# Two of three layer norms in the layers stage: the factor is built in PSUM and VectorE multiplies the stream by it

## Chip, cores and metric

One Trainium2 chip; the kernel runs on one of its cores. The metric is device time in microseconds (us) of one execution. All engines of the core are used: TensorE (PE, with its weight loads as PEld), VectorE (DVE), ScalarE (ACT), GpSimd (POOL) and SyncE (SP), which issues the DMAs.

## What is computed

Eight images of 48 channels and 56 x 56 tokens go through a convolutional NMF block (25 iterations) and then, token by token, through an MLP, linear attention and a feed-forward layer whose products are rounded to 8 bits. The change lies in the layers after the NMF. Cut to these, the reference is:

```python
xl = jnp.transpose(x, (0, 2, 3, 1))
h = layernorm_last(xl, ln2_w, ln2_b)
h = jax.nn.gelu(h @ w1 + b1, approximate=False) @ w2 + b2
x = jnp.transpose(xl + h, (0, 3, 1, 2))
t = _to_tokens(x)
t = t + _L1_attn_ref(_ln_t(t), L1_attn_Wqkv, L1_attn_bqkv, L1_attn_Wff, L1_attn_bff)
t = t + _L1_ffn_ref(_ln_t(t), L1_ffn_W1, L1_ffn_b1, L1_ffn_W2, L1_ffn_b2)
x = _from_tokens(t, x)
```

Each of the three layers begins with a norm over the 48 channels of a token: (v - mean) / sqrt(var + eps). Attention has no softmax, so keys and values can be summed up to one 48 x 48 product per image before any query is used.

## The kernel before

The function nnmf runs first and takes most of the time; the change does not touch it. The function layers then works on pairs of images, four pairs in all. Two images lie beside each other in one tile (rows 0 to 47 and 64 to 111, so 112 rows), and the 3136 tokens are cut into 8 chunks of 392. The stream t holds the tokens of a pair with the mean already taken off (a matmul with a centring matrix does it), so a norm only has to multiply it by 1/sqrt(var + eps).

The work is written out by hand as a software pipeline. A pass has 15 steps (STEPS), and chunk k goes through a stage in the step k + the stage's number: for part A (add, centre, MLP, attention's keys and values) A_ADD, A_CENTRE, A_VAR, A_HIDDEN, A_OUT, A_VAR2, A_KV, A_VK are 0 to 7; for part B (apply attention, feed-forward, restore the means) B_APPLY, B_VAR, B_HIDDEN, B_OUT are 0 to 3. phases runs five passes: pass 0 has part A of pair 0 alone, passes 1 to 3 (a loop) have part A of the next pair beside part B of the one before, pass 4 has part B of the last pair alone. Every engine runs its own list of instructions in the written order; semaphores join the lists. So a step's order on an engine is the order of the if-blocks in that engine's function phase, and an instruction that waits holds back all behind it.

A norm (n is MLP, ATTN or FFN, at A_VAR, A_VAR2 and B_VAR) goes through four engines:

- the square of the stream (ScalarE, for attention GpSimd), then on PE var (L1198): a matmul with ones puts the variance's sum over channels into PSUM bank VAR_BANK + n (MLP 0, attention 1, FFN 2);
- std on ScalarE: Ln (L1109) and Exp (L1112) give std0, a first guess of the factor, and Square (L1115) gives std0_sq;
- layernorm on GpSimd (L1068): scaled = stream x std0;
- normalised on VectorE: L1366 multiplies the variance in PSUM by std0_sq into newton (SBUF), and L1372 gives (1.5/KAPPA - newton) x scaled, which is one Newton step on the guess and the norm's result at once. The result is normed_mlp, normed or quant.

On PE, take makes each user of a PSUM bank wait for the last reader of what stood there before. The variance's banks are shared: keys and values (A_KV, L1277) come in two halves of four matmuls, the first into bank 2 (that of FFN's variance), the second into bank 0 (that of the MLP's):

```python
KV_BANKS = (2, 0)
take(VAR_BANK + n, LN[n]["newton"], c + 1)
take(KV_BANKS[a], S["kv_copied"], 2 * c + a + 1)
```

On VectorE a step of passes 1 to 3 runs in this order: r16 (L1391), t_attn (L1396), result (L1402), FFN's norm, the copy of t out of PSUM (L1409), z (L1415), the cast act8 (L1421, in the page "act<-z"), the MLP's norm, t plus the MLP's output (L1428), the copies of keys and values (L1438), attention's norm. On GpSimd it is scaled for FFN, MLP and attention, x_sum (L1089, the sum that the next chunk starts from) and attention's square (L1073). On PE: FFN's var, B_OUT (L1215), MLP's var, B_APPLY (L1224), B_HIDDEN (L1234), attention's var, restore (L1243), A_CENTRE (L1250), A_VK (L1257), A_OUT (L1266), A_KV (L1277), A_HIDDEN (L1287).

Of the kernel before, what the change touches and what calls it, by code (L numbers as in the profile page):

```python
# [8 lines left out]
ALU = mybir.AluOpType  # L9
AX = mybir.AxisListType  # L10

IMAGES, CHANNELS, SIDE = 8, 48, 56
# [813 lines left out]
WIDE = SECOND + CHANNELS  # L826
# [23 lines left out]
def layers(nc, x_dram, h_dram, out_dram, P):  # L850

    with ExitStack() as ctx:
# [15 lines left out]
        std0_sq = sb("std0_sq", [WIDE, 3, 2, CHUNK])  # L868
        scaled = sb("scaled", [WIDE, 3, 2, CHUNK])
        newton = sb("std_newton", [WIDE, 3, 2, CHUNK])  # L870
        normed_mlp = sb("normed_mlp", [WIDE, 2, CHUNK])
# [90 lines left out]
        with nc.Block() as block:  # L962
# [62 lines left out]
            def _(pool):  # L1025
# [38 lines left out]
                def layernorm(n, task, stream):  # L1064

                    k, c, b = task
                    pool.wait_ge(LN[n]["std0"], c + 1)
                    pool.tensor_tensor(scaled[:, n, b], stream[0:WIDE, k], std0[:, n, b], ALU.mult).then_inc(LN[n]["scaled"], 1)  # L1068

# [5 lines left out]
                def phase(pair_a, pair_b):  # L1075
                    for step in range(STEPS):
                        if task := chunk(step, B_VAR, pair_b):
                            layernorm(FFN, task, t_attn)
                        if task := chunk(step, A_VAR, pair_a):
                            layernorm(MLP, task, t)  # L1080
                        if task := chunk(step, A_VAR2, pair_a):
                            layernorm(ATTN, task, t)
                        if task := chunk(step, A_ADD, pair_a):
# [73 lines left out]
            def _(pe):  # L1157
# [26 lines left out]
                def phase(pair_a, pair_b):  # L1184
# [8 lines left out]
                    def var(n, task):  # L1193

                        k, c, b = task
                        pe.wait_ge(LN[n]["square"], c + 1)
                        take(VAR_BANK + n, LN[n]["newton"], c + 1)
                        pe.matmul(psum[0:WIDE, VAR_BANK + n, 0:CHUNK], pair_ones[:], square[:, n, b], start=True, stop=True)\  # L1198
                            .then_inc(LN[n]["var"], 1)
# [100 lines left out]
            def _(dve):  # L1300
# [58 lines left out]

                def normalised(n, task, out):  # L1360

                    k, c, b = task
                    dve.wait_ge(LN[n]["std0_sq"], c + 1)
                    if k >= 2:
                        dve.wait_ge(LN[n]["normed"], c - 1)
                    dve.scalar_tensor_tensor(newton[:, n, b], psum[0:WIDE, VAR_BANK + n, 0:CHUNK], CHANNELS * EPS_LN,  # L1366
                                             std0_sq[:, n, b], ALU.add, ALU.mult).then_inc(LN[n]["newton"], 1)
                    if n == FFN:
                        dve.wait_ge(prepared, PREPARED)
                    dve.wait_ge(LN[n]["newton"], c + 1)  # L1370
                    dve.wait_ge(LN[n]["scaled"], c + 1)
                    dve.scalar_tensor_tensor(out, newton[:, n, b], 1.5 / KAPPA, scaled[:, n, b], ALU.subtract, ALU.mult,  # L1372
                                             reverse0=True, saturate=False if n == FFN else None).then_inc(LN[n]["normed"], 1)

# [6 lines left out]
                def phase(pair_a, pair_b):  # L1381
                    for step in range(STEPS):
# [21 lines left out]
                        if task := chunk(step, B_VAR, pair_b):  # L1404
                            normalised(FFN, task, quant[:, task[2]])
                        if task := chunk(step, A_CENTRE, pair_a):
# [15 lines left out]
                        if task := chunk(step, A_VAR, pair_a):  # L1422
                            normalised(MLP, task, normed_mlp[:, task[2]])
                        if task := chunk(step, A_OUT, pair_a):
# [14 lines left out]
                        if task := chunk(step, A_VAR2, pair_a):  # L1439
                            normalised(ATTN, task, normed[:, task[0]])  # L1440
                    if pair_a is not None:
# [47 lines left out]
```

## Time and profile before

| | |
|---|---|
| median of 3 runs | 3469.07 us (3468.99 to 3469.62) |
| the profiled execution | 3468.55 us, its span 3466.8 us |
| busy in the span | PE 3217.2 us (93%), VectorE 2922.3 (84%), ScalarE 1966.2 (57%), GpSimd 1749.2 (50%) |
| layers stage | from 2930.87 us of the span (first x_sum) to 3458 us |
| its passes | 0: 2932 to 3024; 1: to 3143; 2: to 3262; 3: to 3381.5; 4: to the end |

In the trace all times are from the span's start. A row of the timeline gives an instruction's start and its duration, and in brackets how long its engine had stood idle before it and what it waited for. Groups of instructions give the busy time in total, the mean duration, and the idle time before them. Two instructions of one VectorE list can overlap by some 0.1 us in the timeline, as one drains while the next begins.

### The profile page before, as it was taken

How to read it: one execution, taken by the hardware profiler on the slowest of the kernel's cores; microseconds unless marked ns; L12 is line 12 of the kernel's file. 1: busy time of each engine (PE TensorE's matmuls, PEld its weight loads, DVE VectorE, ACT ScalarE, POOL GpSimd, SP SyncE). 2: the span in 40 equal slices, each digit the busy share in tenths (PEclk: the TensorE clock that was granted, in tenths of full speed). 3: DMA queues.
4: the chain of work that ended last, by engine and by line, in shares of the span. 5: the costliest groups of instructions: out<-in, count | busy, mean ns of one | idle time of the engine just before them, and what ended most of it. 6: DMA issues, size and time to landing. Idle time of an engine off the chain costs nothing. (4 is left out here: it accounts for less than half of the span.)

```text
span 3466.8 us, 46686 instructions
## 1 busy us (share of the span) xinstructions
PE 3217.2 (93%) x16286; PEld 2638.8 (76%) x16286; DVE 2922.3 (84%) x3230; ACT 1966.2 (57%) x2430; POOL 1749.2 (50%) x810
## 2 busy tenths in 40 slices
PE   5748999999999999999999999999999994888886
PEld 3437888888888888888888888888888883544452
DVE  3956999999999999999999999999999996476663
ACT  3414555555555555555555555555555552797783
POOL 4644555555555555555555555555555553333330
PEclk8878999999999999999999999999999997999995
DMA  5000111111111111111111111111111114110200
GB/s 118 10 14 11 20 18 19 19 18 19 19 18 20 19 19 20 18 19 19 18 19 19 18 19 19 18 19 19 19 19 18 20 31 76 28 29 14 42 14 14
DMA packets 88109, 80.73 MB, mean 23 GB/s; under 512 B 43063, under 2 KB 86911, under 8 KB 86911
## 3 DMA queue, kind: packets, MB, share of 16 engines
q1 hardware_dynamic: 79806, 79.77, 14.8%
q10 hardware_dynamic: 8256, 0.38, 0.2%
q8 instruction: 25, 0.41, 0.0%
q14 instruction: 22, 0.17, 0.0%
HBM read 19.85 MB, written 14.49 MB: 10 GB/s over the span
## 5 line engine op out<-in xcount | busy, mean ns | idle before, releaser
L783 POOL TENSOR_TENSOR h_lo<-h,h_hi 120x1568 fp32r<-120x1568 f32 x192 | 635.3, 3309 | 1171.7 <-DVE group_sum L733 1143.0
L666 ACT ACTIVATE rinv<-banks,bias 96x784 f32<-96x784 f32 x384 | 350.7, 913 | 1113.0 <-PE banks L109 1095.4
L109 PE MATMUL banks<-ratio_hi,taps_hi 120*96 120x392 f32 x2412 | 844.4, 350 | 18.3 <-DVE ratio_lo L561 8.4
L109 PE MATMUL banks<-ratio_lo,taps_hi 120*96 120x392 f32 x2412 | 842.6, 349 | 0.0
L109 PE MATMUL banks<-ratio_hi,taps_lo 120*96 120x392 f32 x2412 | 840.4, 348 | 0.0
L109 PE MATMUL banks<-h_hi,taps_hi 120*96 120x392 f32 x2304 | 801.5, 348 | 22.9 <-POOL h_lo L783 13.1
L109 PE MATMUL banks<-h_hi,taps_lo 120*96 120x392 f32 x2304 | 800.5, 347 | 0.0
L109 PE MATMUL banks<-h_lo,taps_hi 120*96 120x392 f32 x2304 | 798.8, 347 | 0.0
L793 POOL TENSOR_TENSOR ratio_lo<-ratio,ratio_hi 120x1568 fp32r<-120x1568 f32 x192 | 633.7, 3300 | 0.6 <-ACT ratio_hi L702 0.6
L763 DVE TENSOR_TENSOR h<-h,snorm 96x1568 f32<-96x1568 f32 x192 | 568.2, 2959 | 0.1
L714 DVE SCALAR_TENSOR_TENSOR banks<-banks,rinv 96x784 f32<-96x784 f32 x384 | 374.4, 975 | 182.2 <-ACT rinv L669 182.2
L109 PEld LDWEIGHTS banks<-ratio_hi,taps_hi 120*96 120x96 f32 x2412 | 394.5, 164 | 92.6 <-issue 13.0
L109 PEld LDWEIGHTS banks<-ratio_lo,taps_hi 120*96 120x96 f32 x2412 | 394.3, 163 | 53.0
L109 PEld LDWEIGHTS banks<-ratio_hi,taps_lo 120*96 120x96 f32 x2412 | 395.6, 164 | 49.9 <-issue 0.5
L109 PEld LDWEIGHTS banks<-h_hi,taps_hi 120*96 120x96 f32 x2304 | 374.6, 163 | 73.6 <-issue 24.1
L109 PEld LDWEIGHTS banks<-h_lo,taps_hi 120*96 120x96 f32 x2304 | 375.0, 163 | 50.8
L109 PEld LDWEIGHTS banks<-h_hi,taps_lo 120*96 120x96 f32 x2304 | 375.5, 163 | 49.5
L717 DVE SCALAR_TENSOR_TENSOR banks<-banks,rinv 96x784 f32<-96x784 f32 x384 | 375.6, 978 | 13.2
L758 DVE TENSOR_TENSOR h<-banks,h 96x784 f32<-96x784 f32 x384 | 353.4, 958 | 4.6 <-PE banks L109 4.5
L752 DVE TENSOR_TENSOR ratio<-banks,xn 96x784 f32<-96x784 f32 x384 | 353.3, 959 | 0.0
L669 ACT ACTIVATE rinv<-rinv 96x784 f32<-96x784 f32 x384 | 330.1, 860 | 12.2
L680 ACT ACTIVATE h_hi<-h 120x1568 fp32r<-120x1568 f32 x192 | 288.0, 1500 | 7.0 <-PEq L184 7.0
(202 smaller groups left out, 3629.9 us busy)
## 6 DMA issues: line engine op xcount, KB each, us to landing
ratio<-ratio SPq DMA_DIRECT2D x400, 63.0 KB
h<-h SPq DMA_DIRECT2D x384, 63.0 KB
xn<-x_scratch SPq DMA_DIRECT2D x32, 147.0 KB
h_scratch<-h SPq DMA_DIRECT2D x64, 73.5 KB
x_in<-in_x SPq DMA_DIRECT2D x8, 588.0 KB, 9.5
h_in<-h_scratch SPq DMA_DIRECT2D x8, 588.0 KB, 13.1
out<-result SPq DMA_DIRECT2D x8, 588.0 KB, 6.4
x_scratch<-in_x SPq DMA_DIRECT2D x8, 294.0 KB, 6.2
```

The source lines that it names most:

```text
L109: last = pe.matmul(out, T[taps][:, kind, t, :], v[:, g * BLOCKS:(g + 1) * BLOCKS, at:at + SIDE], start=(n == 0), stop=(n == 3 * TAPS - 1))
L666: act.activation(half(rinv, k), bank_half(RECON, k), ACT.Ln, bias=bias[:, 1:2])\
L669: act.activation(half(rinv, k), half(rinv, k), ACT.Exp, scale=-1.0).then_inc(S["rinv_ready"], 1)
L680: act.activation(h_hi[:, n % 2, :, 1:1 + SIDE], rows_of(h[:, n]), ACT.Copy).then_inc(S["h_hi_ready"], 1)
L714: dve.scalar_tensor_tensor(bank_half(RECON, k), bank_half(RECON, k), EPS_NMF, half(rinv, k), ALU.add, ALU.mult).then_inc(S["product_ready" ...
L717: dve.scalar_tensor_tensor(bank_half(RECON, k), bank_half(RECON, k), 2.0, half(rinv, k), ALU.subtract, ALU.mult, reverse0=True).then_inc(S ...
L752: dve.tensor_tensor(half(ratio[0:CORE, n % 2], k), bank_half(RECON, k), half(xn[:, n], k), ALU.mult)\
L758: dve.tensor_tensor(half(h[0:CORE, n], k), bank_half(UPDATE, k), half(h[0:CORE, n], k), ALU.mult)\
L763: dve.tensor_tensor(h[0:CORE, n], h[0:CORE, n], snorm[:].unsqueeze(1).to_broadcast([CORE, GROUPS, BW]), ALU.mult).then_inc(S["h_ready"], 1)
L783: pool.tensor_tensor(h_lo[:, n % 2, :, 1:1 + SIDE], rows_of(h[:, n]), h_hi[:, n % 2, :, 1:1 + SIDE].bitcast(F32), ALU.subtract).then_inc(S ...
L793: pool.tensor_tensor(ratio_lo[:, n % 2, :, 1:1 + SIDE], rows_of(ratio[:, n % 2]), ratio_hi[:, n % 2, :, 1:1 + SIDE].bitcast(F32), ALU.subt ...
```

## The change

FFN's norm stays as it was, product on GpSimd included. For the MLP's and attention's norms GpSimd's product is left out. VectorE now writes the product of variance and std0_sq back into the variance's PSUM bank, then (1.5/KAPPA - that) x std0 into the same bank, and a third instruction multiplies the stream by this factor. The bank is therefore read until the norm is ready, and take lets PE write the bank again only after "normed" in place of "newton"; this holds for all three norms, as the line is shared. VectorE's wait for the result of two chunks ago goes, and the tiles scaled and newton shrink to FFN's part.

```diff
--- before.py
+++ after.py
@@ -866,8 +866,8 @@
         square = sb("square", [FULL, 3, 2, CHUNK])
         std0 = sb("std0", [WIDE, 3, 2, CHUNK])
         std0_sq = sb("std0_sq", [WIDE, 3, 2, CHUNK])
-        scaled = sb("scaled", [WIDE, 3, 2, CHUNK])
-        newton = sb("std_newton", [WIDE, 3, 2, CHUNK])
+        scaled = sb("scaled", [WIDE, 2, CHUNK])
+        newton = sb("std_newton", [WIDE, 2, CHUNK])
         normed_mlp = sb("normed_mlp", [WIDE, 2, CHUNK])
         normed = sb("normed", [WIDE, CHUNKS, CHUNK])
         quant = sb("quant", [WIDE, 2, CHUNK], FP8)
@@ -1065,7 +1065,7 @@
 
                     k, c, b = task
                     pool.wait_ge(LN[n]["std0"], c + 1)
-                    pool.tensor_tensor(scaled[:, n, b], stream[0:WIDE, k], std0[:, n, b], ALU.mult).then_inc(LN[n]["scaled"], 1)
+                    pool.tensor_tensor(scaled[:, b], stream[0:WIDE, k], std0[:, n, b], ALU.mult).then_inc(LN[n]["scaled"], 1)
 
                 def squared(n, task, stream, ready):
                     k, c, b = task
@@ -1076,10 +1076,6 @@
                     for step in range(STEPS):
                         if task := chunk(step, B_VAR, pair_b):
                             layernorm(FFN, task, t_attn)
-                        if task := chunk(step, A_VAR, pair_a):
-                            layernorm(MLP, task, t)
-                        if task := chunk(step, A_VAR2, pair_a):
-                            layernorm(ATTN, task, t)
                         if task := chunk(step, A_ADD, pair_a):
                             k, c, b = task
                             if k == 0:
@@ -1194,7 +1190,7 @@
 
                         k, c, b = task
                         pe.wait_ge(LN[n]["square"], c + 1)
-                        take(VAR_BANK + n, LN[n]["newton"], c + 1)
+                        take(VAR_BANK + n, LN[n]["normed"], c + 1)
                         pe.matmul(psum[0:WIDE, VAR_BANK + n, 0:CHUNK], pair_ones[:], square[:, n, b], start=True, stop=True)\
                             .then_inc(LN[n]["var"], 1)
 
@@ -1357,20 +1353,27 @@
                             .then_inc(prepared, 1)
                     dve.wait_ge(prepared, PREPARED)
 
-                def normalised(n, task, out):
+                def normalised(n, task, out, stream):
 
                     k, c, b = task
+                    variance = psum[0:WIDE, VAR_BANK + n, 0:CHUNK]
                     dve.wait_ge(LN[n]["std0_sq"], c + 1)
-                    if k >= 2:
-                        dve.wait_ge(LN[n]["normed"], c - 1)
-                    dve.scalar_tensor_tensor(newton[:, n, b], psum[0:WIDE, VAR_BANK + n, 0:CHUNK], CHANNELS * EPS_LN,
-                                             std0_sq[:, n, b], ALU.add, ALU.mult).then_inc(LN[n]["newton"], 1)
                     if n == FFN:
+                        dve.scalar_tensor_tensor(newton[:, b], variance, CHANNELS * EPS_LN, std0_sq[:, n, b],
+                                                 ALU.add, ALU.mult).then_inc(LN[n]["newton"], 1)
                         dve.wait_ge(prepared, PREPARED)
+                        dve.wait_ge(LN[n]["newton"], c + 1)
+                        dve.wait_ge(LN[n]["scaled"], c + 1)
+                        dve.scalar_tensor_tensor(out, newton[:, b], 1.5 / KAPPA, scaled[:, b], ALU.subtract, ALU.mult,
+                                                 reverse0=True, saturate=False).then_inc(LN[n]["normed"], 1)
+                        return
+                    dve.scalar_tensor_tensor(variance, variance, CHANNELS * EPS_LN, std0_sq[:, n, b], ALU.add, ALU.mult)\
+                        .then_inc(LN[n]["newton"], 1)
                     dve.wait_ge(LN[n]["newton"], c + 1)
+                    dve.scalar_tensor_tensor(variance, variance, 1.5 / KAPPA, std0[:, n, b], ALU.subtract, ALU.mult,
+                                             reverse0=True).then_inc(LN[n]["scaled"], 1)
                     dve.wait_ge(LN[n]["scaled"], c + 1)
-                    dve.scalar_tensor_tensor(out, newton[:, n, b], 1.5 / KAPPA, scaled[:, n, b], ALU.subtract, ALU.mult,
-                                             reverse0=True, saturate=False if n == FFN else None).then_inc(LN[n]["normed"], 1)
+                    dve.tensor_tensor(out, variance, stream[0:WIDE, k], ALU.mult).then_inc(LN[n]["normed"], 1)
 
 
                 dve.memset(x_in[32:SECOND], 0.0).then_inc(gap_zero, 1)
@@ -1402,7 +1405,7 @@
                             dve.tensor_tensor(result[:, :, k, :], by_block(psum[0:WIDE, OUT_BANK, 0:CHUNK]), by_block(r16[:, b]),
                                               ALU.add).then_inc(S["f_added"], 1)
                         if task := chunk(step, B_VAR, pair_b):
-                            normalised(FFN, task, quant[:, task[2]])
+                            normalised(FFN, task, quant[:, task[2]], t_attn)
                         if task := chunk(step, A_CENTRE, pair_a):
                             k, c, b = task
                             dve.wait_ge(S["centred"], c + 1)
@@ -1420,7 +1423,7 @@
                             dve.wait_ge(S["f_z16"], c + 1)
                             dve.tensor_copy(act8[:, b], z16[:, b], saturate=False).then_inc(S["f_act"], 1)
                         if task := chunk(step, A_VAR, pair_a):
-                            normalised(MLP, task, normed_mlp[:, task[2]])
+                            normalised(MLP, task, normed_mlp[:, task[2]], t)
                         if task := chunk(step, A_OUT, pair_a):
 
                             k, c, b = task
@@ -1437,7 +1440,7 @@
                                 out = keys_values[:, b, 2 * a:2 * a + 2].rearrange("p j i e -> p j (i e)")
                                 dve.tensor_tensor(out, sums, both, ALU.add).then_inc(S["kv_copied"], 1)
                         if task := chunk(step, A_VAR2, pair_a):
-                            normalised(ATTN, task, normed[:, task[0]])
+                            normalised(ATTN, task, normed[:, task[0]], t)
                     if pair_a is not None:
 
                         if pair_b is None:
```

How this moves instructions, at the places that the prediction speaks of. In the rows, banks is PSUM, std is std0, std_sq is std0_sq; after the change line numbers are lower by 4 on PE and higher by 3 on the later lines of VectorE.

PE, passes 1 to 3, from centring to the MLP's first matmul in a full step (before, then the change):

```order
L1250 MATMUL banks<-x_sum,centring 114x392 [waits f_added,x_added]
L1257 MATMUL banks<-keys_values 112x112 [waits kv_copied]
L1257 MATMUL banks<-keys_values 112x112 x3
L1266 MATMUL banks<-act,w 114x392 [waits t_ready,gelu2]
L1266 MATMUL banks<-act,w 114x392 x2
L1277 MATMUL banks<-w_kv,normed 98x224 [waits ffn_newton,attn_normed]
L1277 MATMUL banks<-w_kv,normed 98x224
L1277 MATMUL banks<-w_kv,normed 98x224 [waits mlp_newton]
L1277 MATMUL banks<-w_kv,normed 98x224
L1287 MATMUL banks<-normed_mlp,w 128x392 [waits f_y16,mlp_normed]
```

```order
L1262 MATMUL banks<-act,w 114x392 x2
L1273 MATMUL banks<-w_kv,normed 98x224 [waits ffn_normed,attn_normed]
L1273 MATMUL banks<-w_kv,normed 98x224
L1273 MATMUL banks<-w_kv,normed 98x224 [waits mlp_normed]
L1273 MATMUL banks<-w_kv,normed 98x224
L1283 MATMUL banks<-normed_mlp,w 128x392 [waits f_y16,mlp_normed]
```

No matmul moves; the first half of keys and values waits for FFN's result, the second half for the MLP's result of the same step, each where it waited for newton.

VectorE, passes 1 to 3, around the MLP's norm in a full step (before, then the change); attention's norm, later in the step, changes alike:

```order
L1409 COPY t<-banks 114x392 [waits centred]
L1415 TENSOR_SCALAR z<-y,cols 128x392 [waits f_y16]
L1415 TENSOR_SCALAR z<-y,cols 128x392 x2
L1421 CAST act<-z 128x1176 [waits f_z16,prepared]
L1366 SCALAR_TENSOR_TENSOR std_newton<-banks,std_sq 112x392 [waits mlp_normed,mlp_std0_sq]
L1372 SCALAR_TENSOR_TENSOR normed_mlp<-std_newton,scaled 112x392 [waits mlp_scaled,mlp_newton]
L1428 SCALAR_TENSOR_TENSOR t<-banks,cols,t 114x392 [waits mlp]
```

```order
L1424 CAST act<-z 128x1176 [waits f_z16,prepared]
L1370 SCALAR_TENSOR_TENSOR banks<-banks,std_sq 112x392 [waits mlp_std0_sq]
L1373 SCALAR_TENSOR_TENSOR banks<-banks,std 112x392 [waits mlp_newton]
L1376 TENSOR_TENSOR normed_mlp<-banks,t 112x392 [waits mlp_scaled]
L1431 SCALAR_TENSOR_TENSOR t<-banks,cols,t 114x392 [waits mlp]
```

Two instructions became three, of which two write PSUM; mlp_scaled is now VectorE's own semaphore, set by the second of the three, and no wait for GpSimd is left in these two norms.

GpSimd, passes 1 to 3, a full step from FFN's product to attention's square (before, then the change):

```order
L1068 TENSOR_TENSOR scaled<-t_attn,std 112x392 [waits ffn_std0]
L1067 REGISTER_ALU
L1068 TENSOR_TENSOR scaled<-t,std 112x392 [waits mlp_std0]
L1068 TENSOR_TENSOR scaled<-t,std 112x392 [waits attn_std0]
L1089 TENSOR_TENSOR x_sum<-x_in,h_in 112x392 [waits centred]
L1073 TENSOR_TENSOR square<-t 114x392 [waits mlp_added]
```

```order
L1068 TENSOR_TENSOR scaled<-t_attn,std 112x392 [waits ffn_std0]
L1084 REGISTER_ALU
L1085 TENSOR_TENSOR x_sum<-x_in,h_in 112x392 [waits centred]
L1073 TENSOR_TENSOR square<-t 114x392 [waits mlp_added]
L1067 REGISTER_ALU
```

x_sum stood behind the MLP's and attention's products and their waits; it now follows FFN's product directly, and its own wait is for a chunk centred in the step before.

## Rows read from the trace of the kernel before

**Rows 1.** Windows of pass 1: busy time of each engine, instruction counts, PE clock.

```profile
3024.00:3143.00 119.00, 102.40 (x376) 57.09 (x376) 77.64 (x140) 94.98 (x145) 41.21 (x40) 0.96 0.17 31
```

**Rows 2.** VectorE groups by form, pass 1: busy us, mean ns | idle before.

```profile
L1421 DVE CAST act<-z 128x1176 fp8e5<-128x1176 f16 x8 | 9.4, 1171 | 0.8
L1372 DVE SCALAR_TENSOR_TENSOR normed_mlp<-std_newton,scaled 112x392 f32<-112x392 f32 x8 | 9.2, 1150 | 1.5 <-POOL scaled L1068 1.3
```

**Rows 3.** Timeline, end of the NMF stage: start us, us, engine.

```profile
2882.76 0.56 DVE L739 SCALAR_TENSOR_TENSOR banks<-banks,sinv 96x392 f32<-96x392 f32 x1
...
2883.36 0.56 DVE L744 SCALAR_TENSOR_TENSOR snorm<-banks,sinv 96x392 f32<-96x392 f32 x1
```

**Rows 4.** Waits of PE, layers stage: us in total, times, longest us.

```profile
PE banks L1198 <- DVE std_newton L1366: 11.4, 10, 1.3
...
PE banks L1266 <- DVE t L1409: 10.9, 15, 0.8
```

**Rows 5.** Timeline of pass 1, step 7 (what depends on the MLP norm).

```profile
3088.28 1.01 POOL L1068 TENSOR_TENSOR scaled<-t_attn,std 112x392 f32<-112x392 f32 x1 [4.27 <-ACT std L1112]
...
3089.59 0.57 DVE L1372 SCALAR_TENSOR_TENSOR quant<-std_newton,scaled 112x392 fp8e5<-112x392 f32 x1
...
3091.47 1.63 DVE L1421 CAST act<-z 128x1176 fp8e5<-128x1176 f16 x1
...
3092.85 1.77 PE L1277 MATMUL banks<-w_kv,normed 112*98 112x224 f32 x8
...
3093.01 0.55 DVE L1366 SCALAR_TENSOR_TENSOR std_newton<-banks,std_sq 112x392 f32<-112x392 f32 x1
...
3093.62 0.63 PEld L1277 LDWEIGHTS banks<-w_kv,normed 112*98 112x98 f32 x4 [0.22 <-DVE std_newton L1366]
```

**Rows 6.** Timeline of pass 1, steps 1 and 2 (GpSimd beside VectorE).

```profile
3031.14 1.01 POOL L1089 TENSOR_TENSOR x_sum<-x_in,h_in 112x392 f32<-112x392 f32 x1
3031.34 1.24 DVE L1372 SCALAR_TENSOR_TENSOR quant<-std_newton,scaled 112x392 fp8e5<-112x392 f32 x1
3032.26 3.08 PE L1198 MATMUL banks<-square,pair_ones 114*112 114x392 f32 x4
```

**Rows 7.** Timeline of pass 1, steps 2 and 3 (first two MLP chunks).

```profile
3040.29 0.57 DVE L1366 SCALAR_TENSOR_TENSOR std_newton<-banks,std_sq 112x392 f32<-112x392 f32 x1
...
3041.00 0.88 PE L1198 MATMUL banks<-square,pair_ones 114*112 114x392 f32 x2
```

**Rows 8.** Timeline of pass 1, step 9 (last MLP chunk).

```profile
3113.40 0.77 DVE L1421 CAST act<-z 128x1176 fp8e5<-128x1176 f16 x1
...
3114.20 0.57 DVE L1366 SCALAR_TENSOR_TENSOR std_newton<-banks,std_sq 112x392 f32<-112x392 f32 x1
...
3114.75 1.68 PE L1277 MATMUL banks<-w_kv,normed 112*98 112x224 f32 x8
```

**Rows 9.** Timeline of pass 1, steps 10 to 12 (attention's last chunks).

```profile
3125.45 0.56 DVE L1366 SCALAR_TENSOR_TENSOR std_newton<-banks,std_sq 112x392 f32<-112x392 f32 x1
...
3126.68 0.82 PE L1198 MATMUL banks<-square,pair_ones 114*112 114x392 f32 x2
...
3132.36 0.56 DVE L1366 SCALAR_TENSOR_TENSOR std_newton<-banks,std_sq 112x392 f32<-112x392 f32 x1
...
3133.07 0.88 PE L1198 MATMUL banks<-square,pair_ones 114*112 114x392 f32 x2 [1.28 <-DVE std_newton L1366]
```

**Rows 10.** Timeline of pass 0, steps 7 and 9.

```profile
2980.43 0.57 DVE L1366 SCALAR_TENSOR_TENSOR std_newton<-banks,std_sq 112x392 f32<-112x392 f32 x1 [1.19 <-ACT std_sq L1115]
...
2981.43 1.68 PE L1277 MATMUL banks<-w_kv,normed 112*98 112x224 f32 x8
...
2997.27 0.57 DVE L1366 SCALAR_TENSOR_TENSOR std_newton<-banks,std_sq 112x392 f32<-112x392 f32 x1 [4.01 <-ACT std_sq L1115]
2997.42 1.68 PE L1277 MATMUL banks<-w_kv,normed 112*98 112x224 f32 x8
```

**Rows 11.** Timeline of pass 4, one step, PE.

```profile
3414.11 1.20 PE L1215 MATMUL banks<-act,f 128*112 128x392 fp8e5 x3 [0.57 <-issue]
```

## The prediction, made before the changed kernel was run

> **What bounds the kernel now.** I read the page first, then the windows of the layers stage, then PE's waits, then the timeline of single steps. The NMF before 2932 us is untouched, so only the five passes matter. In the windows of pass 1, PE is busy 102.4 of 119.0 us, ScalarE 95.0, VectorE 77.6, GpSimd 41.2 [rows 1]. That is a pipeline of engines that run in a fixed order; what a change is worth shows in the places where PE, the fullest, stands and waits. The list of PE's waits names VectorE twice where this change acts: the variance matmuls wait for newton 10 times, and A_OUT waits for the copy of t 15 times, up to 0.8 us each [rows 4]. PE's order does not change, so a step becomes longer by what PE must wait beyond the moment at which it would have come to the matmul anyway. I go through the steps of a pass (s0 to s14) for such places.
>
> **Prices.** The old norm on VectorE is two instructions, newton (0.55 us in [rows 5]) and the product [rows 2]. The new one is three. The trace has the first two forms already: in the NMF, a product of bank and SBUF written back to the bank and the next instruction that reads it start 0.60 us apart, 0.56 us each, on 392 elements [rows 3]. So newton to factor to product is 0.60 + 0.60 + 0.56 = 1.76 us. The third, bank x SBUF to SBUF, is taken as 0.56 us too: newton has the same operands and takes 0.55 [rows 5]; nothing else in the trace speaks for more or less, as neither form stretches beside GpSimd. PE reacted 0.06 us after newton's end (3093.01 + 0.55, then the load at 3093.62 [rows 5]). Hence "the norm is ready for PE" comes **1.82 us after newton's start**; newton alone was ready after 0.62, so where PE waited for newton directly it now waits 1.20 us more. The Trainium skill (VectorE: DVE Perf Modes, section on the TRN2 errata) puts the fixed part of a VectorE instruction at 120 cycles when it reads PSUM and 58 from SBUF, 0.065 us apart at its 0.96 GHz; that speaks against feeding the product from PSUM. Here newton from PSUM takes 0.55 us and the SBUF-fed quant 0.57 us undisturbed [rows 5], so the trace shows no such difference; by the page some 40 norms on the path would cost 2.6 us more, an estimate.
>
> **What the change takes away.** GpSimd's 64 products go. VectorE instructions that read only SBUF stretch while GpSimd works: the cast act8 takes 1.17 us on average and 1.63 us beside a product, but 0.77 us in s9, where no product runs; normed_mlp averages 1.15 us [rows 2, 5, 8]. After the change the cast runs alone (0.77 us) and the new product reads one SBUF tile only. The MLP's norm on VectorE is then 1.76 us long against 0.59 + 1.15 = 1.74 us before: no gain there. The cast gains about 0.4 us per chunk, 0.86 in s7.
>
> **What it moves.** x_sum on GpSimd now directly follows FFN's product. In s7 that product ends at 3088.28 + 1.01 = 3089.29, x_sum (1.01 us, [rows 6]) then lasts to 3090.30, and quant, which starts at 3089.59 [rows 5], lies right on it. What that does is seen in s1 already: quant beside x_sum takes 1.24 us and ends 0.43 us after x_sum does (3032.15, 3032.58) [rows 6]. So quant would end at 3090.73 instead of 3090.16: **+0.57 us** in s4 to s7, where FFN's product comes that late; in s2 and s3 x_sum is over before quant begins. The copy of t stands behind quant, and A_OUT waits for it [rows 4].
>
> **The sum, passes 1 to 3**, per pass, in us of PE:
> - s2: FFN's variance waits for quant's end (3032.58 + 0.06) in place of newton; it began at 3032.26 [rows 6]: +0.4.
> - s3: the MLP's second variance began at 3041.00; the first chunk's norm is ready at 3040.29 + 1.82 = 3042.11 [rows 7]: +1.1. B_APPLY, B_HIDDEN and ScalarE's next step queue behind it.
> - s4, s5: the copy of t late by 0.57 each: +1.1.
> - s6, s7: the second half of keys and values now waits for the MLP's norm of the same step. In s7 the cast starts 0.57 later (3092.04) and takes 0.77; newton starts 0.09 before its end, as now (3091.47 + 1.63 - 3093.01), at 3092.72; the norm is ready at 3094.54; the load stood at 3093.62 [rows 5]: +0.92, twice: +1.8.
> - s8 (no x_sum): the same without the 0.57 gives +0.35; s9 is dearer, so I take +0.55.
> - s9: newton starts at 3114.20, behind ScalarE; ready at 3116.02. PE would come to the second half 0.55 us after the first (the load of s7 without its 0.22 us of waiting), at 3115.30 [rows 5, 8]: +0.7.
> - s11: attention's variance began at 3126.68, the norm before it is ready at 3125.45 + 1.82 = 3127.27 [rows 9]: +0.6.
> - s12: the last variance waited for newton directly (1.28 us idle): +1.2 [rows 9].
> - s13: the last chunk's norm is itself on the path to its keys and values: +0.6, the added instruction.
>
> Together 8.05 us; three passes: **24.2 us**.
>
> Pass 0 has no part B and no collision with quant. In s7 the norm is ready at 2980.43 + 1.82 = 2982.25 against 2981.43 + 0.55 = 2981.98, +0.27, taken for s6 to s8; in s9 2999.09 against 2997.97, +1.1 [rows 10]; s11 to s13 as above, +2.4: **4.3 us**. Pass 4 keeps its norm, but its variance waits for quant, 0.62 us later. PE stands idle 0.57 us before the next B_OUT [rows 11], which takes this up to 0.05 us; six steps: **0.3 us**, bounds 0 and 6 x 0.62 = 3.7.
>
> Sum: 24.2 + 4.3 + 0.3 = 28.8 us on 3468.55 us, the profiled execution: 3497.4. The median of the runs is 0.5 us above that execution; I give **3498 us**, +0.8%. About 0.2%, 7 us, is what a measurement of this kernel can tell from no change.
>
> **Rivals.**
> - *Same sums, but no collision with quant* (GpSimd starts x_sum later, or VectorE gets in first). Then s4 and s5 fall to 0, s6 and s7 to 0.35 each: 2.3 us less per pass, 3491 us. Against it: s1 shows the collision, and in the trace GpSimd starts its next instruction as soon as it may.
> - *The waits inside a step are absorbed*, and only those remain that nothing covers: s3 and s11 to s13, (1.1 + 2.4) x 3 + 2.4 = 12.9 us, 3481 us; with s3 and half of the ends covered too, 3474 us, no change. For it: ScalarE and VectorE have idle time. Against: PE has little.
> - *Faster: VectorE's relief decides.* If the cast, not the variance's bank, set the time at which a step goes on, each chunk of passes 1 to 3 would gain the cast's 1.17 - 0.77 = 0.4 us, 24 x 0.4 = 9.6 us: 3459 us. This decides where the new norm is ready before PE comes to the second half of keys and values: in s7 newton would have to start before 3093.40 - 1.82 = 3091.58 us, and the cast alone ends at 3092.24 at the earliest. So it could hold only in steps without keys and values. [...]
> - *PE's clock.* The granted clock is 0.96 on the mean of pass 1 [rows 1]; if the longer waits at the pass ends let it fall earlier there, groups of matmuls of the sizes met there (1.68 us and 0.88 us in [rows 8, 9]) would double, 2.6 us per pass end; I take 2, four times: 3506 us. For it: PE stands still longest there, at 1.28 us [rows 9]. Against: that stretch grows by 1.2 us only.
> - *The change does nothing* is excluded: the instruction lists show the third instruction and the later waits.
>
> **How the numbers follow.** Forecast as summed 50%, without the collision 17%, the clock 14%, the absorbed case 12% (5 points of it as no change), the faster rival 7%. Slower by over 0.2% is then 0.88, within 0.2% 0.05, faster 0.07. The range goes from the absorbed case, 3481, to the clock rival with pass 4's bound, 3506 + 3.4: 3510. It leaves out the faster and the unchanged case and the far tail.
>
> **What would show it.** Right: in PE's waits, the second half of keys and values and the variance matmuls wait for VectorE's third instruction (L1376), in s6 to s9 and once per pass end by about 2.5 us; the cast at 0.77 us throughout; quant about 1.1 us in s4 to s7; passes 1 to 3 each about 127 us instead of 119, pass 0 about 96 instead of 92, pass 4 as now. Wrong: a new instruction far from 0.56 us, quant at 0.57 us everywhere (then the first rival), or a pass length that stays at 119 us although the waits appear, which would mean that another engine had slack to give.

## Result, and the profile after

The changed kernel took 3521.82 us (median; 3518.93 to 3525.34) against 3469.03 us: ratio 1.0154, 95% interval 1.0136 to 1.0171. It is slower, as forecast, but by 52.8 us where 28.8 were forecast, and outside the range of 3481 to 3510. The profiled execution took 3518.93 us, its span 3517.2.

The passes of the changed kernel, from the first B_APPLY of a pass to that of the next (pass 0 from its first centring), as windows. Columns: stretch, us; busy us (count) of PE, PE's loads, VectorE, ScalarE, GpSimd; granted clock; DMA share; GB/s.

```profile
2930.30:3029.57 99.27, 80.31 (x293) 47.52 (x293) 51.81 (x119) 66.20 (x97) 14.50 (x16) 0.89 0.16 25
3029.57:3164.14 134.57, 112.62 (x374) 62.44 (x374) 80.23 (x156) 95.37 (x145) 22.64 (x24) 0.87 0.15 27
3164.14:3300.79 136.65, 114.20 (x374) 63.32 (x374) 80.13 (x156) 95.36 (x145) 22.62 (x24) 0.86 0.16 26
3300.79:3432.71 131.92, 109.02 (x374) 59.48 (x374) 80.33 (x156) 95.36 (x145) 21.67 (x23) 0.91 0.04 9
```

Pass 0 was 92.92 us before, passes 1 to 3 118.92, 119.10 and 119.26: +6.35, +15.65, +17.55 and +12.66; pass 4, to the end of its last result, did not move (76.06 to 76.01). PE has the same matmuls as before (374 instructions in pass 1; [rows 1] counts 376), but in pass 1 it is busy 10 us longer with them, at a granted clock of 0.87 instead of 0.96. That is the first sign that not all of the loss is waiting.

PE's waits in the layers stage of the changed kernel (us in total, times, longest):

```profile
PE banks L1262 <- DVE t L1412: 16.8, 18, 1.3
...
PE banks L1194 <- DVE normed L1376: 12.6, 9, 2.5
PE banks L1194 <- DVE quant L1367: 12.1, 9, 1.9
...
PE banks L1194 <- DVE normed_mlp L1376: 7.1, 8, 1.4
...
PE banks L1273 <- DVE normed_mlp L1376: 3.8, 12, 0.7
```

All four kinds of wait that the prediction named are here: the variance matmuls wait for the finished norm, once per pass end by 2.5 us, FFN's variance waits for quant, the second half of keys and values waits for the MLP's norm, and A_OUT waits 16.8 us for the copy of t, 10.9 before [rows 4]. Of the 12.1 us for quant, 11.4 lie in pass 4, whose length did not change.

VectorE's groups over the layers stage (busy us, mean ns):

```profile
L1373 DVE SCALAR_TENSOR_TENSOR banks<-banks,std 112x392 f32<-112x392 f32 x64 | 36.8, 574 | 2.2
L1370 DVE SCALAR_TENSOR_TENSOR banks<-banks,std_sq 112x392 f32<-112x392 f32 x64 | 36.3, 568 | 11.5 <-ACT std_sq L1111 11.4
L1367 DVE SCALAR_TENSOR_TENSOR quant<-std_newton,scaled 112x392 fp8e5<-112x392 f32 x32 | 26.5, 827 | 3.0
...
L1424 DVE CAST act<-z 128x1176 fp8e5<-128x1176 f16 x32 | 24.7, 773 | 3.3
...
L1376 DVE TENSOR_TENSOR normed_mlp<-banks,t 112x392 f32<-112x392 f32 x32 | 18.1, 566 | 1.1
```

The prices hold: 568, 574 and 566 ns for 0.56 us, the cast 773 ns on the mean, and quant's mean is longer (827 ns for 631).

Where PE's work itself became longer is seen in the timeline of its instructions (start us, us, the idle time before in brackets). First s3, s4 and s5 of pass 1:

```profile
3047.01 1.01 PE L1194 MATMUL banks<-square,pair_ones 114*112 114x392 f32 x2 [1.14 <-DVE normed_mlp L1376]
3047.81 1.51 PE L1220 MATMUL banks<-normed,mix 112*114 112x392 f32 x2
...
3063.16 2.20 PE L1262 MATMUL banks<-act,w 128*114 128x392 f32 x6 [1.26 <-DVE t L1412]
...
3072.64 1.02 POOL L1085 TENSOR_TENSOR x_sum<-x_in,h_in 112x392 f32<-112x392 f32 x1
...
3072.99 1.08 DVE L1367 SCALAR_TENSOR_TENSOR quant<-std_newton,scaled 112x392 fp8e5<-112x392 f32 x1
...
3074.00 0.55 DVE L1412 COPY t<-banks 114x392 f32<-114x392 f32 x1
...
3074.70 3.90 PE L1262 MATMUL banks<-act,w 128*114 128x392 f32 x6 [1.25 <-DVE t L1412]
```

quant lies on x_sum and takes 1.08 us, the copy of t comes behind it, and A_OUT waits 1.25 us instead of some 0.75. In s4 its six matmuls then take 2.20 us; in s5, behind the same wait, 3.90, and in s6 3.58. In s3, B_APPLY behind a wait of 1.14 us takes 1.51 us, where 0.82 is its time at the full clock. These are the two levels of TensorE's clock, 2.4 and 1.2 GHz: the window from s5's B_APPLY to that of s6 shows a granted clock of 0.87, the one before it 1.00.

Then the end of pass 1:

```profile
3144.21 1.68 PE L1273 MATMUL banks<-w_kv,normed 112*98 112x224 f32 x8
3148.39 0.88 PE L1194 MATMUL banks<-square,pair_ones 114*112 114x392 f32 x2 [2.50 <-DVE normed L1376]
3149.11 0.95 PE L1253 MATMUL banks<-keys_values 98*112 98x112 f32 x8
3149.89 3.04 PE L1273 MATMUL banks<-w_kv,normed 112*98 112x224 f32 x8
3153.65 1.83 PE L1253 MATMUL banks<-keys_values 98*112 98x112 f32 x8 [0.72 <-DVE keys_values L1441]
3155.41 3.30 PE L1273 MATMUL banks<-w_kv,normed 112*98 112x224 f32 x8
```

Behind the wait of 2.50 us (1.28 before, [rows 9]) the same eight matmuls go from 1.68 to 3.04 and 3.30 us, and the rest of the pass runs at 1.2 GHz. From this variance to the next pass's first product it is 15.75 us; before it was 10.80 (3133.07 to 3143.87). At the end of pass 2 it is 17.31 us. At the end of pass 3 it is 11.41 us, behind the same wait of 2.50 us: there the clock did not fall.

### The profile page after: what moved, and what is told of

Read it like the earlier page. It is cut to its first block and busy times, and to the rows that moved or that the text cites. A ratio compares the mean times of both kernels' runs of the same rounds, so it can differ in the third digit from the quotient of the medians.

```text
span 3517.2 us, 46550 instructions
## 1 busy us (share of the span) xinstructions
PE 3247.9 (92%) x16286; PEld 2645.1 (75%) x16286; DVE 2936.0 (83%) x3294; ACT 1967.5 (56%) x2430; POOL 1678.1 (48%) x746
```

## Experiments

My theory after the result: the bank held until the norm is ready makes PE wait, the collision of x_sum with quant adds to it, and the clock that falls behind the longer waits doubles what the waits cost. Rivals: the waits alone cost more than I summed, or VectorE's third instruction is what is dear. Each run below was timed beside the kernel before, in 3 rounds (the fifth in 5). Only the kernels with fill compute anything besides the reference's work, small products that nothing reads; none leaves work out.

**First: x_sum ahead of FFN's product on GpSimd** (changed kernel otherwise).

```diff
                 def phase(pair_a, pair_b):
                     for step in range(STEPS):
-                        if task := chunk(step, B_VAR, pair_b):
-                            layernorm(FFN, task, t_attn)
                         if task := chunk(step, A_ADD, pair_a):
...
+                        if task := chunk(step, B_VAR, pair_b):
+                            layernorm(FFN, task, t_attn)
```

> The changed kernel with one block moved: GpSimd does x_sum ahead of FFN's product in each step. Theory (the sum of waits was right, and the other half of the loss is TensorE's clock, which falls to 1.2 GHz after the longer waits): quant is 0.57 us again instead of 1.1, A_OUT's wait for t goes from 1.25 back to 0.75 us, the steps s5 and s6 run at a granted clock of 1.00 instead of 0.87; some 4.5 us less per pass of the loop, about 3508 us. Rival (the clock has no part in it, something else in the step costs): only the 2.3 us per pass of the collision come back, 3515 us, and the clock of the passes stays at 0.87.

Measured 3500.03 us (3493.76 to 3506.74), ratio 1.0094 (1.0077 to 1.0111): 21.8 us of the loss are gone, more than expected. Its timeline, s5 and the end of pass 1:

```profile
3071.99 0.57 DVE L1367 SCALAR_TENSOR_TENSOR quant<-std_newton,scaled 112x392 fp8e5<-112x392 f32 x1
...
3073.21 2.20 PE L1262 MATMUL banks<-act,w 128*114 128x392 f32 x6 [0.75 <-DVE t L1412]
...
3143.56 0.88 PE L1194 MATMUL banks<-square,pair_ones 114*112 114x392 f32 x2 [2.50 <-DVE normed L1376]
3144.28 0.95 PE L1253 MATMUL banks<-keys_values 98*112 98x112 f32 x8
3145.07 1.68 PE L1273 MATMUL banks<-w_kv,normed 112*98 112x224 f32 x8
```

quant takes 0.57 us again, A_OUT waits 0.75 and takes 2.20. At the pass end the wait of 2.50 us is the same as in the changed kernel, yet here the clock stayed: 1.68 us, and 11.42 us to the next pass instead of 15.75. So 4.3 us of this pass end are the clock, and 0.6 (11.42 - 10.80) the longer path. It also shows that the fall is not fixed by the last wait alone; the spread of 13 us among four executions fits a fall that comes in some passes only. That, and why the clock stayed here, is not shown. The clock makes the gain larger than the collision: between the profiled executions of the changed kernel and of this one, s3 to s7 of the three passes, where the collision lies, lose 11.1 us, and the four pass ends, whose wait the edit does not touch, 11.9 us (45.6 instead of 57.5).

**Second: the bank freed at newton.** The three VectorE instructions stay, but newton and factor go to SBUF, into a tile with a slot for each norm.

```diff
-                        take(VAR_BANK + n, LN[n]["normed"], c + 1)
+                        take(VAR_BANK + n, LN[n]["newton"], c + 1)
...
-                    dve.scalar_tensor_tensor(variance, variance, 1.5 / KAPPA, std0[:, n, b], ALU.subtract, ALU.mult,
+                    dve.scalar_tensor_tensor(newton[:, n, b], newton[:, n, b], 1.5 / KAPPA, std0[:, n, b], ALU.subtract, ALU.mult,
...
-                    dve.tensor_tensor(out, variance, stream[0:WIDE, k], ALU.mult).then_inc(LN[n]["normed"], 1)
+                    dve.tensor_tensor(out, newton[:, n, b], stream[0:WIDE, k], ALU.mult).then_inc(LN[n]["normed"], 1)
```

> The changed kernel, but newton and factor are written to SBUF, so that the variance's bank is free after the first of VectorE's three instructions, as before the change; GpSimd's product stays left out. Theory (the holding of the bank is the cost, with the slow clock behind it): the waits of the variance matmuls and of the second half of keys and values go, the clock stays up at the pass ends; what remains is the collision of quant with x_sum and 0.6 us per pass end, 3480 to 3490 us. Rival (the third VectorE instruction itself is the cost): above 3505 us.

Measured 3486.55 us (3483.72 to 3487.88), ratio 1.0046 (1.0030 to 1.0063): 35.3 us are gone with VectorE's work unchanged, so the third instruction is not what is dear. PE's waits in this run:

```profile
PE banks L1262 <- DVE t L1412: 17.4, 18, 1.4
...
PE banks L1194 <- DVE std_newton L1370: 6.0, 7, 1.3
```

No variance waits for a norm any more; the wait for the copy of t is as in the changed kernel, and so is the clock in s5 and s6 of pass 1 (0.87 and 0.88). Most of the rest is the collision with the slow clock behind it: s3 to s7 is 4.2 us longer per pass than before (48.10, 48.14 and 48.10 us). The run frees FFN's bank too, which FFN's norm does not read after newton; what holding that one bank costs was not run by itself.

**Third: PE kept busy in the waits** of the changed kernel, by products into columns that nobody reads.

```diff
+                    def fill(times, bank):
+                        for _ in range(times):
+                            pe.matmul(psum[0:WIDE, bank, 344:456], pair_ones[:], pair_ones[:], start=True, stop=True)
...
+                        if pair_b is not None and n == MLP and k == 1:
+                            fill(4, VK_BANK)
+                        if n == ATTN and k == CHUNKS - 1:
+                            fill(9, H_BANK)
...
+                            if pair_b is not None and k < 3:
+                                fill(4, VK_BANK)
```

> The changed kernel with extra matmuls on PE whose result nobody reads, put where PE waits longest: 4 ahead of the second MLP variance, 4 ahead of A_OUT in s4 to s6, 9 ahead of attention's last variance of a pass. Theory (slow clock after waits): the pass ends run at a granted clock of 1.00 instead of 0.50 to 0.66 and s3, s5, s6 at 1.00 instead of 0.84 to 0.88, passes 1 to 3 come to about 127 us, the whole to 3498 to 3505 us although PE has more to do. Rival (the loss is in the waits alone): no gain, 3522 us or more.

Measured 3503.55 us (3500.88 to 3508.31), ratio 1.0098 (1.0081 to 1.0115): 18.3 us faster than the changed kernel, with every dependence as it was and 25 small products more per pass. s5 and the pass end of pass 1:

```profile
3075.91 0.95 PE L1191 MATMUL banks<-pair_ones 114*112 114x112 f32 x8
3077.23 2.23 PE L1272 MATMUL banks<-act,w 128*114 128x392 f32 x6 [0.37 <-DVE t L1422]
...
3145.82 2.02 PE L1191 MATMUL banks<-pair_ones 114*112 114x112 f32 x18
3148.10 0.91 PE L1202 MATMUL banks<-square,pair_ones 114*112 114x392 f32 x2 [0.26 <-DVE normed L1386]
```

The copy of t comes just as late, but A_OUT takes 2.23 us instead of 3.90. The clock is a cost of its own. The fill does not hold it everywhere: the ends of passes 2 and 3 still take 13.71 and 13.61 us, 11.45 in pass 1.

**Fourth: the kernel before with one word changed**, so that the bank is held until the norm is ready.

```diff
-                        take(VAR_BANK + n, LN[n]["newton"], c + 1)
+                        take(VAR_BANK + n, LN[n]["normed"], c + 1)
```

> The kernel before with one word changed: PE may write a variance bank again only after normed in place of newton; norms and GpSimd's products are as before. Theory (holding the bank is the cost): the norm of the MLP ends 1.2 to 1.95 us after newton, so s3 and s6 to s9 lose 0.5 to 1.5 us each and the pass end 0.6, some 7 us per pass before the clock, 3490 to 3505 us with it. Rival (the third instruction and the missing GpSimd product are the cost): at most 3473 us.

Measured 3502.56 us (3501.99 to 3503.37), ratio 1.0095 (1.0078 to 1.0112): +34.3 us without any change to VectorE or GpSimd. Its waits:

```profile
PE banks L1266 <- DVE t L1409: 10.9, 15, 0.8
PE banks L1277 <- DVE normed_mlp L1372: 10.8, 10, 1.3
...
PE banks L1198 <- DVE normed L1372: 7.5, 4, 1.9
```

The wait for t is the one of before, as no x_sum has moved. The matmuls that wait for norms are those of the change, but the waits are of other lengths, as the bank is held through the old norm: the second half of keys and values waits 10.8 us for 3.8, a pass's last variance 1.9 for 2.5. Granted clock of its passes 1 to 3: 0.93, 0.93, 0.94.

**Fifth: first and second together.** Both edits as above.

> The change's three VectorE instructions and no product on GpSimd, but the factor in SBUF, so that the bank of the variance comes free at the Newton step as before, and GpSimd makes the sum of both inputs ahead of FFN's product. Theory (what the change costs is the bank held until the product, and the collision of the sum with VectorE's FFN product; VectorE's one instruction more per norm costs next to nothing): both causes are gone, and only the product at each pass's end, 0.6 us later, and the second halves of keys and values, some tenths, stay: 3468 to 3478 us, TensorE waiting for the copy of t 0.8 us at most and for normed never in a variance. Rival (VectorE's 24 instructions more per pass cost time wherever the bank is freed, as the second run's rest of 18 us over before would have it): 3480 us or more.

Measured 3476.66 us (3469.89 to 3479.77), ratio 1.0020 (1.0011 to 1.0029): 45.2 of the 52.8 us are gone. The first two runs' gains, 21.8 and 35.3, make 57.1; they overlap, as the ends of passes 1 to 3 ran at the full clock in the profiles of both (11.42 and 11.40 us), and that gain is in both numbers. With the bank free, moving x_sum is worth 9.9 us (3486.55 - 3476.66). The last products of pass 1:

```profile
3133.95 0.88 PE L1194 MATMUL banks<-square,pair_ones 114*112 114x392 f32 x2 [1.28 <-DVE std_newton L1370]
3134.67 0.95 PE L1253 MATMUL banks<-keys_values 98*112 98x112 f32 x8
3135.84 1.75 PE L1273 MATMUL banks<-w_kv,normed 112*98 112x224 f32 x8 [0.22 <-DVE normed L1376]
```

0.22 and then 0.71 us of waiting for the last two norms make 11.86 us to the next pass, 1.06 more than before. In the profiled execution (3471.40 us) the pass ends are all that is left; the executions of 3474 us and more have a mean clock of 0.957 to 0.959, those under 3473 one of 0.960 or more. The theory holds, at the upper end of what it gave.

**Sixth: the kernel before, with PE kept busy where its clock is low.** This tests the clock on the other kernel, and may beat both.

```diff
+                        if n == FFN and (pair_a is None or k < 2):
+                            fill(3 if k == 1 and pair_a is not None else 5)
                         pe.wait_ge(LN[n]["square"], c + 1)
...
+                            if pair_a is None:
+                                fill(3)
                             pe.wait_ge(S["f_act"], c + 1)
```

> The kernel before, with small products that nobody reads put on TensorE where it waits at low clock: five ahead of the first FFN variance of a pass and three ahead of the second, and in pass 4 five ahead of every variance and three ahead of every output. Each takes some 0.22 us at full clock, as in the third run (18 instructions in 2.02 us). Theory (what TensorE does just before decides the granted clock, and the work itself then takes half the time): in the first steps of passes 1 to 3 the rows of 1.5 to 1.66 us become 0.9, up to 4 us per pass, and in pass 4 a step of 9.2 us falls to about 7: 3440 to 3460 us, granted clock over 0.8 in pass 4. Rival (these stretches are bound by the chains over ScalarE and VectorE, or the clock stays): 3465 to 3480 us.

Measured 3453.25 us (3450.73 to 3457.30), ratio 0.9958 (0.9942 to 0.9973): faster than both. A step of pass 4, whole, as a window of this kernel:

```profile
3400.08:3407.28 7.20, 5.48 (x28) 3.30 (x29) 4.03 (x10) 3.59 (x7) 1.01 (x1) 1.00 0.00 0
```

and of the kernel before, where the row of [rows 11] lies in the step ahead:

```profile
3415.89:3425.10 9.21, 6.84 (x12) 2.29 (x12) 4.02 (x10) 3.69 (x7) 1.01 (x1) 0.50 0.00 1
```

The other engines' work is the same; PE has 16 matmul instructions more and the step is 2.01 us shorter, at a clock of 1.00 for 0.50. Pass 4 as a whole took 63.23 us at a granted clock of 0.91, 76.06 at 0.56 before: 12.8 of the 15.6 us between the two profiled executions. Passes 1 to 3 gained less than expected (118.84, 117.30 and 119.35 us): only their first steps had been at the low clock, and it fell in other places. In s0 and s3 of pass 3 it fell again, and in s4 of pass 1 it fell behind the usual wait for the copy of t:

```profile
3052.76 3.77 PE L1274 MATMUL banks<-act,w 128*114 128x392 f32 x6 [0.76 <-DVE t L1417]
```

**Seventh: the change, filled at the pass end alone** (the nine products of the third run).

> The change, with nine small products that nobody reads ahead of attention's last variance alone, in its wait of 2.50 us. Theory (at the end of a pass it is the clock's fall behind this wait that costs: from the last variance to the next pass's first product 15.75 us in pass 1 of the changed kernel, 11.42 us in the first run, where the same wait was there and the clock stayed): 4.3 us in each pass in which the clock fell, two or three of the three in a run: 3508 to 3517 us. Rival (the end of the pass is longer because of the wait alone, or the steps s3, s5 and s6 hold all of the clock's price): 3519 us or more.

Measured 3511.95 us (3507.58 to 3512.98), ratio 1.0122 (1.0107 to 1.0138): 9.9 us less than the changed kernel, of the third run's 18.3. The remaining 8.4 fit its fills in s3 to s6: s3 to s7 takes 49.69, 49.24 and 48.54 us here, as in the changed kernel (49.25, 48.51 and 49.74), and 45.2 in the third run. From the last variance to the next pass it is 11.45 us in passes 1 and 3; in pass 2 the clock fell all the same (13.60).

**Eighth: fifth and sixth together.**

> The fifth run's kernel (the change's three VectorE instructions without GpSimd's product, bank freed at the Newton step, sum of the inputs first) with the sixth run's unread products at the start of passes 1 to 3 and in pass 4. Theory (the fifth run is over before only by about 1 us per pass at the end of each pass, where the last keys and values wait 0.2 and 0.7 us for normed, and by the clock in some executions; VectorE's 40 us of fewer GpSimd products buy nothing, since nothing waited for GpSimd): 3454 to 3464 us, that is the sixth run's 3453 and some us more. Rival (once TensorE keeps its clock, GpSimd's relief is worth time): below 3450 us.

Measured 3461.95 us (3457.86 to 3465.29), ratio 0.9980 (0.9970 to 0.9990), 8.7 us over the sixth run, as the fifth was 8.5 over before. The rival falls: no gain from GpSimd's relief shows. In its profile pass 1 ends 12.22 us after its last variance (10.80 before), the clock falls in those last waits, and the next pass's first product takes 1.65 us, where it takes 0.92 in the sixth run.

## Why the prediction was wrong in size

Pass 1 in four stretches, from PE's starts of B_APPLY in s0, s3 and s7, the last variance, and the next pass's first product (us):

| stretch | before | after | more | forecast for it | third run |
|---|---|---|---|---|---|
| s0 to s3 | 16.77 | 18.24 | 1.47 | 1.5 | 19.59 |
| s3 to s7 | 43.98 | 49.25 | 5.27 | 2.0 | 45.19 |
| s7 to the last variance | 47.37 | 51.33 | 3.96 | 3.95 | 51.24 |
| to the next pass | 10.80 | 15.75 | 4.95 | 0.6 | 11.45 |
| pass | 118.92 | 134.57 | 15.65 | 8.05 | 127.47 |

- **What bounds, and the sign.** Right: PE is the engine whose waits decide, and GpSimd's and VectorE's relief does not. The rival "faster" (VectorE's relief decides) falls: the cast did fall to 0.77 us, as it said, and in the fifth and eighth runs no gain shows from it. (That no product runs beside the cast in s9 was misread: one starts 0.29 us after it, at 3113.69, and the cast took 0.77 us all the same.) The Trainium skill (SBUF — State Buffer, Who interferes with whom) says that a VectorE instruction with at most one SBUF input, outside the modes that use two ports, does not contend with GpSimd. The new product hardly tests this, as only 1 of 64 ran beside a GpSimd instruction; the factor agrees, as it took 0.57 us in all five places beside one, and 0.75 to 0.83 in the five of the second run, where it reads two tiles in SBUF (in pass 1, 3079.77 and 3075.64).
- **Prices.** Right to 0.02 us. The dearer fixed part that the Trainium skill (VectorE: DVE Perf Modes, section on the TRN2 errata) gives for reading PSUM would have shown as a factor that is dearer from the bank than from SBUF. The measurement decides against it here: 0.57 us from the bank, and 0.57 us from SBUF in the second run in the 59 of 64 cases with no GpSimd instruction beside it.
- **The collision of quant with x_sum.** Right as a mechanism: quant 1.08 us for 1.1, A_OUT's wait +0.5 for +0.57. The rival without it (3491 us) falls.
- **The sum of the waits.** In pass 1, s0 to s3 and s7 to the last variance came to within 0.03 us, and s7 from its B_APPLY to the MLP's first matmul to 0.86 for 0.92 (3085.70 to 3094.46 before, 3097.06 to 3106.68 after). Between s3 and s7 the waits alone are worth less than my 2.0: in the third run, where the clock holds, B_APPLY to B_APPLY grew by 0.34 in s4 and 0.02 in s5 for 0.57 each (in s5 PE had waited 0.32 us for ScalarE's copy o further on anyway), and by 0.88 in s6 for 0.92. So in s4 and s5 the later copy of t was absorbed in part.
- **The step that failed: the sum at a constant clock.** I put every group of matmuls at its old duration. The rows of after show them at 1.2 GHz behind the longer waits in s3, s5 and s6 of pass 1 and at its end: 49.25 - 45.19 = 4.1 and 15.75 - 11.45 = 4.3 us per pass, against the third run, where the clock stays in both (what that run is longer in s0 to s3 lies in the first step, 4.37 us for 3.63, and in the third, 8.38 for 7.76). That is 8.4 of pass 1's 15.65; without it the pass would stand at about 126 us, near the forecast's 127. The clock was one of my rivals, but placed at pass ends alone, at 2 us each, with 14%: the place in s3 to s6 was missing, and the price of the pass end was half of the measured 4.3, as I doubled two groups where all to the end of the pass doubled. My argument against it, that the stretch grows by only 1.2 us, is refuted by the ends of passes 0 to 2. The kernel before had shown the price: four variance matmuls in 3.08 us in [rows 6], where two take 0.82 or 0.88 in [rows 7] and [rows 9], and in s0 of pass 1 a wait of 1.28 us, as long as the one that I called the longest, with 1.65 us behind it:

```profile
3027.14 1.65 PE L1198 MATMUL banks<-square,pair_ones 114*112 114x392 f32 x2 [1.28 <-ACT square L1103]
```

- **Passes 2 and 3.** There s3 to s7 took 48.51 and 49.74 us (45.20 and 45.19 in the third run) and the pass ends 17.31 and 11.41. Counted against some 45.2 us for s3 to s7 and 11.42 for a pass end at the full clock (first run), the clock has about 22 of the three passes' 45.9 us. About 24 are left for the waits, where I had summed 24.2. That agreement is closer than its parts: the waits in s3 to s7 came to about 1.3 us for 2.0, and s0 to s3 grew by 2.47 and 2.23 us in passes 2 and 3 for 1.5.
- **Pass 0**: +6.35 for 4.3. Its last variance waits 2.50 us too, and the products behind it take 1.28, 1.70 and 2.27 us instead of 0.88, 0.95 and 1.68: 2.26 of the 6.35 us lie behind this variance, where I had 0.6. **Pass 4**: no change for 0.3.

Over the kernel, the added waits come from the bank and from the collision: freeing the bank gives back 35.3 us (second run), and moving x_sum on top of that 9.9 (fifth). Holding the bank slows the kernel before by 34.3 us (fourth), there through its own norm, and x_sum moved alone gives 21.8 (first), about half of it at pass ends where the clock stayed. These numbers have the clock in them: it is no third cause beside the two, as it fell behind waits that they made longer, and filling the waits returned 18.3 us (third), with clocks of 0.95, 0.93 and 0.92 in passes 1 to 3, so not all of it. What stays open: which waits are followed by a fall. In the changed kernel A_OUT waited 1.26 us in s4 without one in pass 1 and with one in pass 2. 2.50 us at the pass end were followed by one in passes 0 to 2, by none in pass 3 and by none at the four pass ends of the first run's profile; there 1.06 us in s3 were followed by one in each pass. The sixth run has one behind 0.76 us. So the length of the wait alone does not decide.

## What to carry to other kernels

When an edit saves an instruction or a tile by keeping a PSUM bank in use longer, look at who writes that bank next: the wait of that matmul, not the engine's busy time, is the price. Where TensorE is the bound, price an added wait twice, once as time and once as the matmuls behind it at half the clock, and give the second its own end of the range at every place where a wait grows, not only at the longest. And read the granted clock by stretch before tuning anything else: here, unread products in existing waits made the kernel before 14.9 us faster, while the rearranged norm was slower than the old one with such products (eighth run against sixth) and without them.

## What the hardware showed that I had not expected

Waits of 1.14, 1.25 and 2.50 us, in a pass in which PE is busy for 112.62 of 134.57 us, were followed by matmuls at 1.2 GHz: six of 2.20 us in all took 3.90. Behind waits as long in other passes the clock stayed. The Trainium skill (TensorE: Matmul & The Clock Gate, section "A second HAM failure mode: psum-queue depth-cycling") tells of a kernel whose clock swings between both levels because PE stands idle for short moments between its groups of matmuls; the rows here agree, with the granted clock at 0.84 to 0.88 in such windows (s3, s5, s6). The other direction was as large: with 16 matmul instructions more in a step of pass 4 the step fell from 9.21 to 7.20 us.
